# Attention with split fp32 operands: VectorE splits Q, GpSimd splits K in other steps, ScalarE rounds both moved halves of P in one step

## What was changed

In each pair GpSimd splits the two halves of K in the fourth and eighth step after the pair's first chunk is begun (all of these are steps 0, 4, 8, 12, ... of the count), and no longer Q. VectorE splits the two halves of Q, and makes all four low tiles of h instead of two. ScalarE makes both high halves of a moved group in the third step of four, where the second half was made in the fourth. The semaphore of the splits becomes three, and the DMAs of K and Q have slots of their own.

```diff
+PAIR_START = (None, 1, 13, 29, 45)
+def split_at(q, has_next):
+    for j in range(1, PAIRS + 1 if has_next else PAIRS):
+        for half in range(2):
+            if q == PAIR_START[j] + 3 + 4 * half:
+                return j, half
+    return None
+def split_q_at(q, has_next):
...
+            if q == PAIR_START[j] + 9 + 2 * half:
+                return j, half
+def copy_at(q, has_next):
...
+        slots = [PAIR_START[j] + after for after in (5, 9, 11, 13)]
 # ScalarE
-                    elif i % 2 == 1 and i > 3:
-                        moved_hi(P, i // 4 - 1, 1)
-                    elif i == 3 and (p > 0 or has_prev):
-                        moved_hi(P - 1, 3, 1)
...
                     if i % 4 == 2 and i > 2:
-                        moved_hi(P, i // 4 - 1, 0)
+                        for half in range(2):
+                            moved_hi(P, i // 4 - 1, half)
 # VectorE
+            def split_q(P, par, half, count):
+                dve.wait_ge(qkv32_done, P * CHUNKS + 5 + half)
+                rows, cols = (slice(0, D), slice(D, P128)), slice(half * HALF, (half + 1) * HALF)
+                for hd in range(2):
+                    last = nc.vector.tensor_copy(Q[rows[hd], par, hd, cols], kq32[rows[hd], half, :])
+                last.then_inc(early_hi_done, 1)
+                dve.wait_ge(early_hi_done, count)
+                for hd in range(2):
+                    last = nc.vector.tensor_tensor(kq32[rows[hd], half, :], kq32[rows[hd], half, :],
+                                                   as32(Q[rows[hd], par, hd, cols]), ALU.subtract)
+                last.then_inc(q_split[half], 1)
...
-                        if (k := found(H_SLOTS, q - 1)) is not None and k < 2:
+                        if (k := found(H_SLOTS, q - 1)) is not None:
                             h_lo_tile(n + 1, k)
+                    if (j := split_q_at(q, has_next)) is not None:
+                        split_q(n * PAIRS + j[0], j[0] % 2, j[1], splits(n, *j))
 # GpSimd
-                    if has_next and (k := found(H_SLOTS, q)) is not None and k >= 2:
-                        h_lo_tile(n + 1, k)
-                    if (j := qkv_at(q - 1, has_next)) is not None and j[1] not in (2, 3):
-                        split_kq(n * PAIRS + j[0], j[0] % 2, j[1])
+                    if (j := split_at(q, has_next)) is not None:
+                        P_next = n * PAIRS + j[0]
+                        split_kq(P_next, j[0] % 2, j[1], P_next * CHUNKS + j[1] + 1, splits(n, *j))
```

More of the change, by code:

```diff
@@ L49 @@
 LAST = N_IMG - 1
-QKV_SLOTS = [b + 2 * c for b in (1, 13, 29, 45) for c in range(CHUNKS)]
-VT_SLOTS = [b + 7 + 2 * j for b in (1, 13, 29, 45) for j in range(PIECES)]
+PAIR_START = (None, 1, 13, 29, 45)
+QKV_SLOTS = [b + 2 * c for b in PAIR_START[1:] for c in range(CHUNKS)]
+VT_SLOTS = [b + 7 + 2 * j for b in PAIR_START[1:] for j in range(PIECES)]
 PROJ_SLOTS = [25, 27, 41, 43, 57, 59, 61, 63]
@@ L122, in qkv_at, with splits @@
     return None if j is None or (j >= 18 and not has_next) else (j // CHUNKS + 1, j % CHUNKS)
+def split_at(q, has_next):
[5 more added lines that the diff above has]
+def split_q_at(q, has_next):
+    for j in range(1, PAIRS + 1 if has_next else PAIRS):
+        for half in range(2):
+            if q == PAIR_START[j] + 9 + 2 * half:
+                return j, half
+    return None
+def splits(n, j, half):
+    return 2 + 8 * n + 2 * (j - 1) + half + 1
+def copy_at(q, has_next):
+    for j in range(1, PAIRS + 1 if has_next else PAIRS):
+        slots = [PAIR_START[j] + after for after in (5, 9, 11, 13)]
+        if q in slots:
+            return j, (0, 1, 4, 5)[slots.index(q)]
+    return None
 def proj_at(q, has_prev, has_next):
@@ L259, in build @@
         kq_hi_done = sem("kq_hi_done")
-        split_done = sem("split_done")
+        early_hi_done = sem("early_hi_done")
+        k_split = sem("k_split")
+        q_split = [sem(f"q_split{i}") for i in range(2)]
         mul_done = sem("mul_done")
@@ L406, in copy_k @@
             def copy_k(P, par, half):
-                sp.wait_ge(split_done, P * 4 + 1 + half)
+                sp.wait_ge(k_split, P * 2 + 1 + half)
                 cols = slice(half * HALF, (half + 1) * HALF)
@@ L413, in move_q @@
             def move_q(P, par, half):
-                sp.wait_ge(split_done, P * 4 + 3 + half)
+                sp.wait_ge(q_split[half], P + 1)
                 cols = slice(half * HALF, (half + 1) * HALF)
@@ L528, in body @@
                         read_turned((i // 4 - 1) % QUADS)
[L529 to L532, removed]
+                    if (j := copy_at(q, has_next)) is not None:
+                        if j[1] < 2:
+                            copy_k(n * PAIRS + j[0], j[0] % 2, j[1])
+                        else:
+                            move_q(n * PAIRS + j[0], j[0] % 2, j[1] - 4)
                     if (c := proj_at(q - 2, has_prev, has_next)) is not None:
@@ L823, in qkv32 @@
                 if t == 2:
-                    act.wait_ge(split_done, P * 4 + 1 + half)
+                    act.wait_ge(k_split, P * 2 + 1 + half)
                 nc.scalar.activation(v32[:, cols] if t == 1 else kq32[:, half, :], bank, ACT.Identity,
@@ L906, in body @@
                     if i % 4 == 2 and i > 2:
-                        moved_hi(P, i // 4 - 1, 0)
+                        for half in range(2):
+                            moved_hi(P, i // 4 - 1, half)
                     elif i == 2 and (p > 0 or has_prev):
-                        moved_hi(P - 1, 3, 0)
+                        for half in range(2):
+                            moved_hi(P - 1, 3, half)
                     if (j := a_hi_at(q, has_prev, has_next)) is not None:
@@ L1085, in _ @@
                     last = nc.vector.tensor_copy(K[rows[hd], 0, hd, 0, cols], kq32[rows[hd], half, :])
-                last.then_inc(kq_hi_done, 1)
-                dve.wait_ge(kq_hi_done, half + 1)
+                last.then_inc(early_hi_done, 1)
+                dve.wait_ge(early_hi_done, half + 1)
                 for hd in range(2):
@@ L1090, in _ @@
                                                    as32(K[rows[hd], 0, hd, 0, cols]), ALU.subtract)
-                last.then_inc(split_done, 1)
+                last.then_inc(k_split, 1)
             v_lo(0, 0, 0)
@@ L1171, in _, with split_kq @@
         def _(pool):
[L1174 to L1180, removed]
+            def split_kq(P, par, c, computed, count):
                 t, half = c // 2, c % 2
                 cols = slice(half * HALF, (half + 1) * HALF)
-                pool.wait_ge(qkv32_done, P * CHUNKS + c + 1 if computed is None else computed)
+                pool.wait_ge(qkv32_done, computed)
                 rows = (slice(0, D), slice(D, P128))
                 hi = [Q[rows[hd], par, hd, cols] if t == 2 else K[rows[hd], par, hd, 0, cols] for hd in range(2)]
-                count = P * 4 + (c if c < 2 else c - 2) + 1
                 for hd in range(2):
@@ L1195, in split_kq @@
                     ins = nc.gpsimd.tensor_tensor(lo, kq32[rows[hd], half, :], hi[hd].bitcast(fp32), ALU.subtract)
-                ins.then_inc(split_done, 1)
-                pool.wait_ge(split_done, count)
+                if t == 2:
+                    ins.then_inc(q_split[half], 1)
+                    pool.wait_ge(q_split[half], P + 1)
+                else:
+                    ins.then_inc(k_split, 1)
+                    pool.wait_ge(k_split, P * 2 + 1 + half)
             def moved_lo(P, k):
@@ L1230, in _ @@
             root(0)
-            pool.wait_ge(split_done, 2)
+            pool.wait_ge(k_split, 2)
             for c in (4, 5):
-                split_kq(0, 0, c, FIRST.index(c) + 1)
+                split_kq(0, 0, c, FIRST.index(c) + 1, c - 3)
             def body(n, has_prev, has_next):
```

## The program it belongs to

```python
h = _group_norm(x, norm_w, norm_b)                      # 32 groups
qkv = jnp.einsum('nchw,oc->nohw', h, qkv_w) + qkv_b[None, :, None, None]
q, k, v = jnp.split(qkv, 3, axis=1)                     # each (N, 8, 64, 1024)
attn = jnp.einsum('nhds,nhdt->nhst', q, k) * 64 ** -0.5
attn = jax.nn.softmax(attn, axis=-1)
out = jnp.einsum('nhst,nhdt->nhds', attn, v).reshape(N, C, H, W)
out = jnp.einsum('nchw,oc->nohw', out, proj_w) + proj_b[None, :, None, None]
return out + x
```

## The kernel as it stood

| | us |
|---|---|
| measured, median of 3 | 4419.04 |
| profiled execution: its time / its span | 4417.13 / 4415.3 |
| TensorE matmuls busy | 4013.1 (91%) |
| VectorE busy | 3142.2 (71%) |
| ScalarE busy | 2882.3 (65%) |
| GpSimd busy | 2815.9 (64%) |
| GpSimd on the chain that ended last | 41% of the span (TensorE 32%) |
| GpSimd, one split of half of K in the stretch shown: multiplications / subtractions | 2.13 / 2.63 |
| VectorE idle before its maxima, in total | 988.0 |
| granted TensorE clock, mean | 0.987 |

### Its profile

How to read it: one execution, slowest core, us unless ns; L and a number is a source line. 1 busy time by engine, 2 the same in 40 slices (tenths; PEclk the granted TensorE clock), 3 DMA queues, 4 the chain that set the end, 5 groups by cost and what they waited for, 6 DMA issues and landing times.

```text
span 4415.3 us, 75324 instructions
## 1 busy us (share of the span) xinstructions
PE 4013.1 (91%) x23168; PEld 3433.4 (78%) x23168; DVE 3142.2 (71%) x4062; ACT 2882.3 (65%) x4881; POOL 2815.9 (64%) x1708
## 2 busy tenths in 40 slices
PE   7889999999999999899999999999999999998997
PEld 5778787777877778787777787777777777787886
DVE  7777777677776767767767676777777777677764
ACT  5666666666666666666666666666666666666763
POOL 3666666666666666666676666756656675666653
PEclk9999999999999999999999999999999999999998
DMA  7767677677767667677776776767777677676775
GB/s 249 213 179 226 205 225 208 204 219 212 229 209 213 208 204 233 198 229 207 213 219 204 223 215 204 230 200 228 203 210 229 201 219 212 201 229 201 212 213 172
DMA packets 799012, 939.24 MB, mean 213 GB/s; under 512 B 62928, under 2 KB 596688, under 8 KB 798544
## 3 DMA queue, kind: packets, MB, share of 16 engines
q1 hardware_dynamic: 798544, 933.63, 70.8%
HBM read 521.81 MB, written 310.90 MB: 189 GB/s over the span
## 4 chain that ended last, share of the span: by engine, by line
POOL 41%; PE 32%; issue 16%; DVE 5%; ACT 3%; DMA 1%; POOLq 1%; SPq 0%; ACTq 0%; DVEq 0%
POOL pt_lo L1204 18%; PE ps_o L696 10%; PE ps_f L604 9%; PE ps_s L675 9%; POOL kq L1195 5%; POOL K L1195 4%; PE ps_t L659 4%; POOL U L1212 3%; POOL K L1189 3%; POOL Q L1189 2%; POOL a_lo L1217 2%; DVE pt_lo L943 2%; POOL h_lo L1176 2%; DVE nmax L937 1%; DVE prob L949 1%
## 5 line engine op out<-in xcount | busy, mean ns | idle before, releaser
L937 DVE TENSOR_REDUCE nmax<-ps_s 128x1 f32<-128x1024 f32 x1024 | 1240.6, 1212 | 988.0 <-PE ps_s L675 980.3
L1204 POOL TENSOR_TENSOR pt_lo<-pt_lo,pt_hi 128x1024 fp32r<-128x1024 f32 x512 | 1237.6, 2417 | 564.2 <-ACT pt_hi L813 517.8
L800 ACT ACTIVATE prob<-ps_s,nmax 128x1024 f32<-128x1024 f32 x1024 | 1148.5, 1122 | 479.7 <-DVE nmax L937 419.0
L696 PE MATMUL ps_o<-pt_hi,V 128*128 128x256 f32 x4096 | 1080.1, 299 | 315.9 <-POOL pt_lo L1204 279.1
L675 PE MATMUL ps_s<-K,Q 128*128 128x512 f32 x4096 | 1161.5, 406 | 27.3 <-ACT prob L800 21.5
L696 PEld LDWEIGHTS ps_o<-pt_hi,V 128*128 128x128 f32 x4096 | 785.0, 192 | 442.7 <-POOL pt_lo L1204 241.7
L808 ACT CAST pt_hi<-ps_t 128x512 fp32r<-128x512 f32 x1024 | 551.3, 590 | 817.0 <-PE ps_t L659 814.1
L696 PE MATMUL ps_o<-pt_lo,V 128*128 128x256 f32 x4096 | 1023.9, 285 | 0.0
L604 PE MATMUL ps_f<-h_hi,w_ring 128*128 128x512 f32 x3024 | 1011.9, 395 | 0.0
L675 PEld LDWEIGHTS ps_s<-K,Q 128*128 128x128 f32 x4096 | 741.6, 191 | 165.9 <-ACT prob L800 28.0
L696 PEld LDWEIGHTS ps_o<-pt_lo,V 128*128 128x128 f32 x4096 | 789.8, 193 | 2.0
(11 more groups left out here) (98 smaller groups left out, 3662.4 us busy)
## 6 DMA issues: line engine op xcount, KB each, us to landing
p_scr<-prob SPq DMA_DIRECT2D x2048, 128.0 KB, 3.0
pt_lo<-p_scr SPq DMA_DIRECT2D x512, 512.0 KB, 4.3
w_ring<-w_scr SPq DMA_DIRECT2D x251, 512.0 KB, 4.2
K<-K SPq DMA_DIRECT2D x256, 256.0 KB, 5.8
x_t<-x SPq DMA_DIRECT2D x64, 512.0 KB, 4.9
Q<-kq SPq DMA_DIRECT2D x256, 128.0 KB, 3.6
R<-r_scr SPq DMA_DIRECT2D x128, 256.0 KB, 3.9
res<-x SPq DMA_DIRECT2D x120, 256.0 KB, 3.5
```

What stands on the lines that cost most here:

```text
L696: last = nc.tensor.matmul(ps_o[:, 0:GW], V[:, par, t, g // 4, :], probs, start=(t == 0 and j == 0), stop=(t == ST - 1 and j == 1))
L800: nc.scalar.activation(prob[:, home(i), :], ps_s[:, i % 2, :], ACT.Exp, bias=nmax[:, i % 2:i % 2 + 1], accum_out=rsum[:, par, i:i + 1]).th ...
L937: nc.vector.tensor_reduce(nmax[:, i % 2:i % 2 + 1], ps_s[:, i % 2, :], AX, ALU.max, negate=True).then_inc(max_done, 1)
L1204: nc.gpsimd.tensor_tensor(moved_half(pt_lo, half), moved_half(pt_lo, half).bitcast(fp32), moved_half(pt_hi, half).bitcast(fp32), ALU.subtr ...
```

## Forecast, written ahead of the run

TensorE was taken to bound the kernel, busy 4013.1 of 4415.3 us. From 4419 us, 220 us of waits for GpSimd were taken off and 45 us of returning delay added: about 4245 us, range 4150 to 4370.

## On the chip

The edit cost 1.2% of the run time.

The changed kernel took 4473.24 us (median of 4 runs, 4465.39 to 4487.71) against 4418.03 us of the kernel before in the same comparison: ratio 1.0125, 95% interval 1.0091 to 1.0158. It is slower by 1.25%, which is clear of the noise but under 2%; 4245 us, with a range of 4150 to 4370, was forecast.

What follows compares the result with a forecast made beforehand.

Steps and rivals of the forecast that it cites:

- The wait for GpSimd: TensorE's P.V product waiting for the moved tiles' low parts from GpSimd: some 220 of 279 us expected to go.
- VectorE's price: Work VectorE takes over: 280 us of Q splits and 39 us for h, raising it from 3142 to about 3460 us.
- The allowance of 45 us: Delay returning to TensorE from VectorE's splits among maxima and P subtractions, and from ScalarE's second high half: 45 us.
- Placing the split by busy shares: Most of VectorE's added work was claimed to fit into its 988 us of idle time in front of its maxima.
- the sum: Whole kernel's time: 4419 - 220 + 45 = about 4245 us.
- ScalarE's two high halves of a moved group in one step: Lets GpSimd's second low part follow the first directly; delay before the next exponential was included in the 45 us.
- The other side: VectorE's 126 splits stretched 2 to 3 us each beside GpSimd, TensorE waiting: about 4480 us; chance of slower 0.08.

## Review

### Why the prediction was wrong

**The wait for GpSimd would go: right.** It was put at 220 of 279.1 us, and 276 went: TensorE waited 2.8 us for the moved low parts after the change. With Q split on GpSimd behind the moved tiles, and nothing split on VectorE, the kernel took 4266.4 us, 3.5% under the kernel before.

**VectorE's price: the step that failed.** The prediction priced the splits of Q that VectorE takes over at 280 us, by 0.422 us for a cast and 0.687 us for a subtraction, taken from the only such instructions in the kernel before, which run at its start, where GpSimd does not work beside them. In their new place they took 335.6 + 200.2 = 535.8 us. The first half's split stands in the very step in which GpSimd subtracts the moved tiles, and VectorE's casts wait for the end of such a subtraction: 4.52 us for a pair of casts there, 0.85 us for the pair of the second half two steps later. Of the 126 casts of the first halves 113 were held, and each ended within 0.3 us after a GpSimd subtraction. The Trainium skill, page "SBUF — State Buffer", section "SBUF: two separate sides", says that VectorE shares its second pair of ports with GpSimd, and that whichever instruction starts first has that pair for its whole length while the other one waits. The trace agrees: a cast of 64x2, 0.14 us at its shortest, took up to 2.38 us beside a GpSimd subtraction, and the subtraction that reads PSUM, for P's low part, kept its 673 ns. h's low tiles, priced at 39 us more, took 60 us more; that they stayed as long when the casts' hold was taken away (2.0 us each in the largest group) says that they are not the main cause.

**The main cause.** This hold, on top of the split's own 2.2 us, makes VectorE late: 6 us of split in a step of some 4.3 us. VectorE's maximum, its addition of the output and its subtraction for V's low part stand behind it in program order, and TensorE's next product of P and V waits for V's low part, 233.6 us in 111 waits where it had been 9.4 us. With the hold alone taken away (GpSimd's subtraction cut to 8 columns in those steps, VectorE's instructions and their order unchanged) the kernel took 4247.8 us against 4473.2, and the casts 0.415 us against 1.332. Of the difference 156 us are the wait for V's low part and 67 us TensorE's busy time, at a mean granted clock of 0.987 instead of 0.972. TensorE waited 2.8 us for GpSimd's low parts before that edit and 2.2 us after it, so GpSimd's saved time is not what it gained by. So the hold costs about 225 us, more than the change gains without it (a ratio of 0.9614 to the kernel before). About half of the hold costs nothing without the split's own work: with Q split on GpSimd, two held casts of two columns on VectorE left the time as it was (4269.0 against 4266.4 us). Whether the whole hold would need that work is not shown.

**The allowance of 45 us for delays that come back to TensorE** measured 285 us of waits for V's low part and the output's addition, where there had been 20. The 234 us for V's low part are the split's; the 51 us for the output's addition are not, as they stay with Q split on GpSimd. Placing the split by busy shares hid this: VectorE had 988 us of idle time in front of its maxima, but not 6 us in that step. Moved one step later, the split still met the end of GpSimd's second subtraction and stood in the step next to the other half's, and the kernel took 4457.5 us; without the hold that was left there it took 4322.0 us.

**The clock was not in the sum.** TensorE's busy time rose by 39 us for the same instructions, at a mean granted clock of 0.972 instead of 0.987. A product of 16 matmuls took 3.41 us at 0.53 behind a wait of 3.71 us, and 2.00 us at 1.00 behind one of 0.73. With the hold taken away the mean clock was 0.987 again, and the busy time 3985 us.

**ScalarE's two high halves of a moved group in one step** were counted as a gain, with a small price for the next exponential in the allowance. With VectorE's split in place they cost: with the second half back in the fourth step the kernel took 4414.1 us, no different from before and 59 us less than with the change, though VectorE's casts were held as long. The loss against the kernel before therefore needs both; the loss against the forecast is mostly the hold. Some 22 of the 59 us are waits for the output's addition: once per image VectorE's short group-norm instructions are held by GpSimd's two subtractions and the K split that now follow each other at once, 2.8 us for TensorE instead of 1.2. How the rest comes about stays open. What the hold on the casts would cost with ScalarE's part as before was not measured.

**The other side** was named with the right mechanism: VectorE held up beside GpSimd, 2 to 3 us at each of 126 splits, 4480 us. Over 126 splits the stretch was (535.8 - 280) / 126 = 2.0 us, nearly all of it in the 63 first halves. That 4480 lies so near to 4473 is in part luck: it is below what its own 2 to 3 us would add to 4245, and neither the clock nor ScalarE's 59 us was in it. Slower was given a chance of 0.08, though the kernel before showed the hold already: the same scaling took 2.155 us in the mean on one buffer and 0.788 on another. On the first buffer it took 2.2 to 2.3 us in each of the 15 images in which it ran beside a GpSimd subtraction, and 0.807 us in the one in which it did not. That row should have set the price of the casts.

### What to carry to other kernels

Price an instruction that moves to VectorE by what GpSimd does in that same step, not by the same instruction elsewhere: one that works from SBUF to SBUF can last as long as the GpSimd instruction beside it (a cast of two columns took 2.38 us here). Look for rows whose mean differs between buffers for one and the same shape; they can show the hold before any change is made, and the timeline tells whether GpSimd ran beside the longer ones. And where a late engine makes TensorE stand, look at the granted clock behind the wait, and add what the next matmuls cost there: 3.41 us instead of 2.00 for sixteen of them here, behind a wait of 3.71 us.

### What had not been expected of the hardware

A VectorE cast of 64x2 elements took from 139 to 2384 ns, by how much of a GpSimd subtraction was still to run when it began. VectorE's own busy share counts such waiting as work: of the 3747.4 us, some 231 were casts that stood still. The hold goes the other way as well: of GpSimd's 512 subtractions for the moved tiles, 2.4 us as a rule, 16 took from 2.8 to 4.03 us, and beside each of the 16 stood one of VectorE's subtractions for h's low tiles.
